# Moving transposes and projections between the slots of a pipelined attention kernel, with the products with values left in pairs

## The chip, the cores and the metric

The kernel runs on one core of a Trainium2 chip. The metric is the device time of one execution in microseconds (us). Before the change the median of three runs is 261.99 us (261.87 to 262.78).

## What is computed

Eight batches of 256 rows with 256 features pass a gated cross-attention layer and then a gated feed-forward part. Cut to what matters:

```python
x = x + tanh(g_xattn) * attention(layernorm(x), ctx, ctx)   # 16 heads of 16
y = layernorm(x)
gf = global_net(mean(y))                       # three small layers
out = y
for _ in range(3):
    tf = coupling_net(out)                     # four layers, gelu between
    coupling = 0.1 + adaptive_range * (0.7 * gf + 0.3 * tf - 0.5) * 2.0
    out = out + coupling * twist(out)          # quarters swapped, some negated
x = x + tanh(g_ffn) * out
```

## The kernel before

The engines run hand-ordered programs that meet through semaphores. There is no planner: the order in which each engine's code lists its work is the order in which it is done, and a wait holds all that is listed behind it on that engine.

The attention is a pipeline over batches in steps 1 to 9 (`run_steps`). In step s five stages work on five batches: A on batch s+1 (context and x are transposed, keys and queries projected), B on batch s-1 (scores whose row maxima are taken, values projected), C on batch s-2 (scores again with the maxima folded in, exponentials, products with values), D on batch s-3 (outputs transposed, normalised, projected and added to x), E on batch s-4 (the new state is transposed). Stage A is at work up to step 6, B up to step 8, C from step 2 to 9, D from step 3, E from step 4.

Each step has eight slots, j = 0 to 7. A slot of TensorE (PE) begins with `scores`: four products for maxima (L681) and four for exponentials (L689). It waits there for the reductions of the slot before (`max_bank_free`) and the exponentials of the slot before (`exp_bank_free`), two PSUM banks each. Behind the scores stand the slot's other blocks: products with values in pairs of slots (`times_value_pair`, L750) in slots 0, 2, 4 and 6, of which slot 0 does the last pair of the batch before; `transpose_outputs` (L777), `transpose_max` (L767), transposes of context, x, normed outputs and state (`transposes`, L640), and projections (`product`, L646).

ScalarE (ACT) takes two exponentials at the start of each slot (L1175) and then, in the order of `step`, the copies out of PSUM: `split_k` and `split_q` (L1069), `copy_values`, `copy_context`, `copy_x_t` (L1112), `copy_outputs`, `copy_normed`, `copy_max`, `copy_state` (L1163). VectorE (DVE) takes two maxima a slot (`max_of`, L1379) and then the low parts of what ACT split (`low_q` and `low_k`, L1427; `split_context`, `split_normed`), statistics, `norm_outputs`, `residual_sum`, and in some steps parts of the feed-forward weights (`split_w1`). GpSimd (POOL) normalises x and the state, SyncE (SP) issues loads and the copies that stack queries, keys and maxima for the scores.

Three PSUM banks, `misc[0]` to `misc[2]`, serve all blocks other than scores and products with values. `USES` lists for each bank who uses it and in which order within a step, with the semaphore that tells that the use before is over; `free_bank` waits for it. Before the change `misc[0]` has outputs' halves (o_a, o_b), normed outputs and the output projection y; `misc[1]` maxima of half 1, values, context, keys and state; `misc[2]` x, maxima of half 0 and queries.

In step 2 the output bias is multiplied (`output_bias`, L858) behind slot 7, and DVE's `prepare_gates` behind its slot 7 uses it together with `tanh_g`, which ACT makes behind its own slot 7 (L1240). In step 7 `copy_max` for half 0 issues two DMAs from ACT's own queue (L1142). In steps 8 and 9 `products` (L800) of the feed-forward part's first layer fill what stage A has left free; `split_hi` and `split_lo` prepare their operands. Behind step 9 a tail does the rest of the attention of the last batches, the global net, and the feed-forward cycles in twelve units.

## Time and profile before

| | |
|---|---|
| runs, median (lowest to highest) | 261.99 us (261.87 to 262.78) |
| the profiled execution | 261.96 us |
| its span, first to last instruction | 260.2 us |
| PE busy | 239.6 us, 92% |
| DVE busy | 192.8 us, 74% |
| ACT busy | 168.6 us, 65% |
| POOL busy | 125.9 us, 48% |
| mean granted TensorE clock | 0.99 of 2.4 GHz |

Busy time is the share in which an engine has an instruction at work. Matmuls overlap one another, so the length of a block of matmuls is read from the start of its first one to the start of the next block, and a start without a wait shows an engine that is held by its own work. The windows are cut at the starts of slot 0's scores: step 2 begins at 30.09 us, step 3 at 49.54, step 4 at 69.38, step 5 at 88.88, step 6 at 108.44, step 7 at 127.93, step 8 at 145.68, step 9 at 167.47, and the last pair of products with values begins at 188.47.

### The profile page before, as it was taken

The page shows a single profiled execution, that of the slowest core. Times are in us where ns is not written, and L with a number is a line of the kernel's source. Part 1 is how long each engine was busy: PE and PEld are TensorE (multiplying, and loading weights), DVE is VectorE, ACT ScalarE, POOL GpSimd, SP SyncE. Part 2 cuts the span into 40 slices and gives each one's busy share as a digit, 9 for nine tenths or more (in the row PEclk, how much of TensorE's full clock was granted, in tenths as well). Part 3 has the DMA queues.
Part 4 walks back from the last instruction along what each step waited for, and adds up shares of the span by engine and source line. Part 5 has one row for each costly group of instructions (what it writes and reads, how often), then busy time and mean ns, then how long its engine had stood idle before and what let it go on. Part 6 is the DMA issues. An engine that isn't in the chain of part 4 may idle for free.

```text
span 260.2 us, 5753 instructions
## 1 busy us (share of the span) xinstructions
PE 239.6 (92%) x1970; PEld 169.7 (65%) x1970; DVE 192.8 (74%) x478; ACT 168.6 (65%) x362; POOL 125.9 (48%) x194
## 2 busy tenths in 40 slices
PE   7789898999999999999998899999999898999970
PEld 7667665778678678678675567666675665566540
DVE  5589888689989989988986966821422439999876
ACT  2455476567667767767776767767684636765664
POOL 5999935903353343350250430093291799990012
PEclk9999999999999999999999999999999999999995
DMA  5974556254045044033033000000000000000044
GB/s 162 289 244 158 164 153 217 77 164 169 0 145 187 4 144 147 5 120 132 0 124 129 3 3 5 1 3 3 3 1 0 3 0 0 1 0 4 0 161 163
DMA packets 24726, 21.37 MB, mean 82 GB/s; under 512 B 3850, under 2 KB 24666, under 8 KB 24698
## 3 DMA queue, kind: packets, MB, share of 16 engines
q1 hardware_dynamic: 23126, 19.93, 23.4%
q10 hardware_dynamic: 1044, 0.93, 1.0%
q8 instruction: 16, 0.26, 0.4%
q0 software_dynamic: 528, 0.14, 0.4%
q14 instruction: 12, 0.10, 0.1%
HBM read 5.97 MB, written 2.10 MB: 31 GB/s over the span
## 4 chain that ended last, share of the span: by engine, by line
PE 67%; DVE 20%; ACT 4%; DVEq 3%; issue 3%; ACTq 1%; POOL 0%; POOLq 0%
PE bank L646 19%; PE bank L750 11%; PE bank L681 10%; PE bank L800 8%; PE bank L640 6%; PE bank L689 4%; DVE mixed L1607 4%; DVE neg_max L1379 3%; PE bank L777 3%; DVE x L1572 3%; PE bank L968 2%; PE bank L829 1%; DVE uv L1595 1%; PE bank L820 1%; DVEq L1604 1%
## 5 line engine op out<-in xcount | busy, mean ns | idle before, releaser
L1379 DVE TENSOR_REDUCE neg_max<-bank 128x2 f32<-128x512 f32 x128 | 82.0, 683 | 12.9 <-PE bank L681 12.6
L1175 ACT ACTIVATE probs<-bank 128x512 f32<-128x512 f32 x128 | 70.1, 604 | 19.0 <-PE bank L689 17.0
L681 PE MATMUL bank<-k_st,q_st 63*128 63x256 f32 x256 | 47.2, 309 | 3.3 <-ACT probs L1175 2.0
L689 PE MATMUL bank<-q_st,k_st 64*128 64x256 f32 x256 | 47.3, 311 | 0.0
L681 PEld LDWEIGHTS bank<-k_st,q_st 63*128 63x128 f32 x256 | 32.9, 185 | 17.8 <-issue 9.7
L513 POOL TENSOR_TENSOR var_eps<-mean_var_all,eps 128x2 f32<-128x2 f32 x8 | 1.6, 204 | 72.4 <-DVE mean_var_all L1422 72.4
L689 PEld LDWEIGHTS bank<-q_st,k_st 64*128 64x128 f32 x256 | 32.7, 185 | 2.5 <-issue 2.4
L750 PE MATMUL bank<-probs,v_sl 128*32 128x256 f32 x512 | 34.3, 385 | 0.0
L829 PE MATMUL bank<-v_sl,w_sb 128*128 128x512 f32 x48 | 23.6, 614 | 0.5 <-ACT v_sl L1077 0.5
L559 POOL TENSOR_SCALAR xr<-x,mean_var_all,rstd_all 128x256 f32<-128x256 f32 x16 | 22.4, 1405 | 0.0
L750 PEld LDWEIGHTS bank<-probs,v_sl 128*32 128x32 f32 x512 | 13.4, 109 | 10.0 <-ACT probs L1175 0.4
L528 POOL TENSOR_SCALAR xn<-x_in,mean_var,rstd 128x256 f32<-128x256 f32 x14 | 17.0, 1222 | 0.7
L550 POOL TENSOR_SCALAR x2n<-x,mean_var_all,rstd_all 128x256 f32<-128x256 f32 x14 | 17.0, 1224 | 0.7
L513 POOL TENSOR_TENSOR var_eps<-mean_var,eps 128x2 f32<-128x2 f32 x8 | 1.6, 194 | 32.6 <-DVE mean_var L1405 32.6
L564 POOL TENSOR_SCALAR tw<-xr 128x128 f32<-128x128 f32 x32 | 16.9, 550 | 0.7
L646 PE MATMUL bank<-x_t,wq_t 128*128 128x256 f32 x64 | 16.1, 392 | 0.9 <-ACT x_t L1112 0.9
L1084 ACT ACTIVATE probs<-bank,b_sb 128x512 f32<-128x512 f32 x12 | 8.2, 687 | 12.5 <-PE bank L829 12.5
L1077 ACT ACTIVATE v_sl<-bank,b_sb 128x512 f32<-128x512 f32 x24 | 15.2, 687 | 1.7 <-PE bank L820 1.5
L829 PEld LDWEIGHTS bank<-v_sl,w_sb 128*128 128x128 f32 x48 | 8.1, 189 | 9.9 <-issue 6.5
L646 PEld LDWEIGHTS bank<-x_t,wq_t 128*128 128x128 f32 x64 | 11.4, 189 | 3.3 <-DVE wq_t L1334 1.1
L1069 ACT ACTIVATE q_hi<-bank,bqk 128x256 fp32r<-128x256 f32 x16 | 6.8, 471 | 10.4 <-PE bank L646 8.6
L1317 DVE TENSOR_TENSOR ot_lo<-bank,ot_hi 128x512 fp32r<-128x512 f32 x8 | 5.4, 675 | 9.5 <-ACT ot_hi L1151 9.5
(203 smaller groups left out, 529.7 us busy)
## 6 DMA issues: line engine op xcount, KB each, us to landing
q_st<-q_hi SPq DMA_DIRECT2D x32, 128.0 KB, 2.1
k_st<-k_hi SPq DMA_DIRECT2D x30, 128.0 KB, 2.1
x_in<-in_x_dram SPq DMA_DIRECT2D x8, 256.0 KB, 3.1
c_in<-in_ctx_dram SPq DMA_DIRECT2D x8, 256.0 KB, 3.2
q_st<-q_lo SPq DMA_DIRECT2D x16, 128.0 KB, 2.2
k_st<-k_lo SPq DMA_DIRECT2D x16, 128.0 KB, 2.1
out_dram<-x SPq DMA_DIRECT2D x4, 256.0 KB, 2.2
out_dram<-x SPq DMA_DIRECT2D x7, 128.0 KB, 1.8
```

Source lines behind the costliest of these rows:

```text
L528: last = nc.gpsimd.tensor_scalar(xn[:, t, :], x_in[:, a.n(), t, :], mean_var[:, t, 0:1], rstd[:, t:t + 1], ALU.subtract, ALU.mult)
L550: last = nc.gpsimd.tensor_scalar(x2n[:, t, :], x2[:, d.n(), t, :], mean_all[:, d.n(), t:t + 1], rstd_all[:, d.n(), t:t + 1], ALU.subtract, ...
L559: last = nc.gpsimd.tensor_scalar(xr[:, b, t, :], x2[:, b, t, :], mean_all[:, b, t:t + 1], rstd_all[:, b, t:t + 1], ALU.subtract, ALU.mult)
L564: last = nc.gpsimd.tensor_scalar(tw[:, b, :, to * Q:(to + 1) * Q], xr[:, b, :, of * Q:(of + 1) * Q], factor, None, ALU.mult)
L646: last = nc.tensor.matmul(psum, lhs_t, rhs, start=(i == 0), stop=(i == len(pairs) - 1))
L681: return nc.tensor.matmul(psum[:, t * S:(t + 1) * S], q_st[b.ring][rows, j, t * P:(t + 1) * P], k_st[b.ring][rows, j, :], start=True, stop ...
L689: return nc.tensor.matmul(st_bank[e][:, i * S:(i + 1) * S], k_st[c.ring][rows, 2 * g + i, t * P:(t + 1) * P], q_st[c.ring][rows, 2 * g + i ...
L750: last = nc.tensor.matmul(pv_bank[SLOT * i:SLOT * (i + 1), g % 2 * S:(g % 2 + 1) * S], v_sl[:, c.u, t, 4 * g + i, :], probs[:, j % 4, 2 * ...
L800: last = nc.tensor.matmul(uv_psum(n)[:, :], x_part[p % 2][ci][:, k // TC, k % TC * P:(k % TC + 1) * P], w_part[:, ci, :], start=(i == 0), ...
L829: last = nc.tensor.matmul(l2_bank[:, :], w2_sb[:, ci, :], h1[n % 2][:, ci, :], start=(ci == 0), stop=(ci == C - 1))
L1175: nc.scalar.activation(probs[:, j % 4, 2 * e_row:2 * e_row + 2, :].rearrange("p i s -> p (i s)"), st_bank[e_row][:, :], ACT.Exp, scale=DK ...
L1379: nc.vector.tensor_reduce(neg_max[:, j // 4, i, j % 4, :], max_psum(b, j, i)[:, :].rearrange("p (t s) -> p t s", t=TC), AX.X, ALU.max, neg ...
```

## The change

The blocks of PE other than scores and products with values are dealt out to other slots, and the copies on ACT and the work on DVE follow. The pairs of products with values stay in slots 0, 2, 4 and 6.

| slot | PE before, behind the scores | PE after, behind the scores |
|---|---|---|
| 0 | pair, outputs half 0, maxima half 1 | pair |
| 1 | values, outputs half 1 | maxima half 1, values, context |
| 2 | pair, context | pair, outputs half 1, state |
| 3 | normed outputs, x | normed outputs, keys |
| 4 | pair, maxima half 0, keys | pair |
| 5 | output projection | maxima half 0, output projection (step 2: output bias) |
| 6 | pair, state | pair, outputs half 0 of the batch in stage C, x |
| 7 | queries | queries |

With this, `misc[0]` now serves maxima, outputs and normed outputs, `misc[1]` context, keys and x, `misc[2]` values, state, y and queries. `probs` has eight parts instead of four, so ACT's exponentials wait for products with values of the batch before and no longer for those of four slots before; some buffers share room (`rooms`) to make space. `split_hi(0)` moves from step 8 to the end of step 7 and `split_lo(0)` to slot 0 of step 8; first-layer products keep their number and move between slots of steps 8 and 9. The core of the diff:

```diff
+        USES = [
+            [("max1", "C", max_t_copied, 2, 2), ("o_b", "D", o_normed, 2, 2), ("o_nt", "D", ot_lo_done, 1, 1),
+             ("max0", "B", max_t_copied, 2, 1), ("o_a", "C", o_normed, 2, 1)],
+            [("c_t", "A", ct_lo_done, 1, 1), ("k", "A", k_lo_done, 2, 2), ("x_t", "A", x_t_copied, 1, 1)],
+            [("v", "B", v_done, 1, 1), ("x2_t", "E", state_ready, 2, 2), ("y", "D", x2_done, 1, 1), ("q", "A", q_lo_done, 2, 2)],
+        ]
+        TURNS = {(2, "c_t"): (k_lo_done, 2 * 3), (2, "v"): (q_lo_done, 2 * 3), (2, "max0"): (v_done, 2),
+                 (2, "q"): (max_t_copied, 3), (2, "o_a"): (wo_bv_added, 1), (TAIL, "x2_t"): (uv_done, TP), (TAIL, "y"): (ot_lo_done, B)}
...
-        FIRST_PRODUCTS = (2, 3, 4, 7)
+        FIRST_PRODUCTS = (2, 3, 6, 7)
+        SECOND_PRODUCTS = (1, 2, 3, 5)
...
@@ PE, step
-                    if j == 0:
-                        if d:
-                            if d.base == 0:
-                                pe.wait_ge(wo_bv_added, 1)
-                            transpose_outputs(st, d, 0)
+                    if j == 1:
                         if c:
                             transpose_max(st, c, 1, "max1")
-                    if j == 1:
                         if b and st.base > 1:
                             project_v(st, b, 0)
                             project_v(st, b, 1)
+                        if a and st.base > 1:
+                            transpose_context(st, a)
+                    if j == 2:
                         if d:
                             transpose_outputs(st, d, 1)
-                    if j == 2 and st.base == LAST:
-                        transpose_state(st, e)
-                    if j == 2 and a and st.base > 1:
-                        transpose_context(st, a)
+                        if e:
+                            transpose_state(st, e)
                     if j == 3:
                         if d:
                             transpose_normed(st, d)
                         if a and st.base > 1:
-                            transpose_x(st, a)
-                    if j == 4:
+                            project_k(st, a)
+                    if j == 5:
                         if b and st.base > 1:
                             transpose_max(st, b, 0, "max0")
+                        if d:
+                            project_y(st, d)
+                        if st.base == 2:
+                            output_bias()
+                    if j == 6:
+                        if c:
+                            transpose_outputs(st, c, 0)
                         if a and st.base > 1:
-                            project_k(st, a)
-                    if j == 5 and d:
-                        project_y(st, d)
-                    if j == 6 and e and st.base < LAST:
-                        transpose_state(st, e)
+                            transpose_x(st, a)
...
-                if st.base == 2:
-                    output_bias()
...
-            transpose_outputs(tail, last, 0)
...
@@ ACT, step
-                            if i == 0 and (c.base > 0 or j >= 4):
-                                act.wait_ge(pv_done, c.count(8, j - 3))
+                            if i == 0 and c.base > 0:
+                                act.wait_ge(pv_done, c.count(8, j - 7))
...
                     if j == 3:
                         if d:
                             copy_normed(d)
                         if a and st.base > 1:
-                            copy_x_t(a)
+                            split_k(a)
                     if j == 4:
+                        if e:
+                            copy_state(e, bank_for("x2_t", e))
                         if c:
                             copy_outputs(c, 0)
-                        if b and st.base > 1:
-                            copy_max(b, 0, "max0")
-                        if a and st.base > 1:
-                            split_k(a)
-                    if j == 7:
-                        if e and st.base < LAST:
-                            copy_state(e, misc[bank_of("x2_t")])
-                        if a and st.base > 1:
-                            split_q(a)
+                    if j == 5 and b and st.base > 1:
+                        copy_max(b, 0, "max0")
+                    if j == 6 and a and st.base > 1:
+                        copy_x_t(a)
+                    if j == 7 and a and st.base > 1:
+                        split_q(a)
+                    if j == 7 and st.base == B - 1:
+                        split_hi(0)
...
@@ DVE, step
-                    if j == 0 and d:
-                        norm_outputs(d, 0)
+                    if j == 0 and 2 < st.base < B:
+                        low_q(At(st.base))
...
-                    if j == 1 and 1 < st.base < B:
-                        if st.base == 2:
-                            dve.wait_ge(q_lo_done, 4)
+                    if j == 1 and st.base == 2:
+                        dve.wait_ge(q_lo_done, 4)
                         low_q(At(st.base))
-                    if j == 2 and d:
-                        norm_outputs(d, 1)
-                    if j == 4 and 1 < st.base and st.base + 2 < B:
+                    if j == 1 and 1 < st.base and st.base + 2 < B:
                         input_statistics(At(st.base + 2))
-                    if j == 3 and a and st.base > 1:
-                        split_context(a)
+                    if j == 2:
+                        if d:
+                            norm_outputs(d, 1)
+                        if a and st.base > 1:
+                            split_context(a)
...
+                    if j == 7 and c:
+                        norm_outputs(c, 0)
...
-                    if 3 <= st.base <= 6 and j == 5:
-                        split_w1(2 * (st.base - 3))
-                        split_w1(2 * (st.base - 3) + 1)
+                    if 3 <= st.base <= 6 and j in (1, 3):
+                        split_w1(2 * (st.base - 3) + j // 2)
-                    if st.base == B and j == 1:
+                    if st.base == B and j == 0:
                         split_lo(0)
```

## Rows read from the trace of the kernel before

**Rows 1.** The page, section 1 (busy us, share, instructions) and section 2's clock line:
```profile
PE 239.6 (92%) x1970; PEld 169.7 (65%) x1970; DVE 192.8 (74%) x478; ACT 168.6 (65%) x362; POOL 125.9 (48%) x194
...
PEclk9999999999999999999999999999999999999995
```

**Rows 2.** Windows of steps 2, 3, 5, 7, 8, 9: length, then busy us:
```profile
30.09:49.54 19.45, 17.74 (x163) 12.81 (x162) 14.83 (x34) 13.27 (x29) 11.99 (x22) 1.00 0.56 170
49.54:69.38 19.84, 19.53 (x195) 14.15 (x194) 18.45 (x41) 13.01 (x26) 5.86 (x8) 1.00 0.35 110
...
88.88:108.44 19.56, 19.56 (x200) 14.50 (x200) 17.70 (x42) 14.14 (x32) 8.06 (x10) 1.00 0.29 98
...
127.93:145.68 17.75, 16.01 (x171) 11.05 (x171) 14.19 (x32) 11.80 (x24) 4.73 (x6) 1.00 0.27 93
145.68:167.47 21.79, 21.37 (x194) 14.91 (x194) 16.69 (x35) 16.14 (x38) 4.72 (x6) 1.00 0.01 3
167.47:188.47 21.00, 20.61 (x162) 13.48 (x161) 6.05 (x18) 15.19 (x34) 10.78 (x15) 1.00 0.01 2
```

**Rows 3.** Timeline of PE, step 5 (start us, length, engine, line, operation, tiles, count):
```profile
88.88 0.38 PE L681 MATMUL bank<-k_st,q_st 63*128 63x256 f32 x1
...
89.55 1.07 PE L750 MATMUL bank<-probs,v_sl 128*32 128x256 f32 x16
90.56 0.66 PE L777 MATMUL bank<-ident,o_t 128*128 128x128 f32 x4
91.05 0.27 PE L767 MATMUL bank<-ident,max_parts 128*32 128x128 f32 x1
91.25 0.38 PE L681 MATMUL bank<-k_st,q_st 63*128 63x256 f32 x1
...
91.92 0.50 PE L646 MATMUL bank<-wkv_hi,ct_hi 128*128 128x256 f32 x2
...
93.44 0.60 PE L777 MATMUL bank<-ident,o_t 128*128 128x128 f32 x4
93.97 0.38 PE L681 MATMUL bank<-k_st,q_st 63*128 63x256 f32 x1
...
99.61 0.28 PE L767 MATMUL bank<-ident,max_parts 128*32 128x128 f32 x1
99.65 0.48 PE L646 MATMUL bank<-ct_hi,wkv_hi 128*128 128x256 f32 x2
...
101.26 0.39 PE L681 MATMUL bank<-k_st,q_st 63*128 63x256 f32 x1
```

**Rows 4.** Timeline of DVE, step 5, with the idle time before and its releaser:
```profile
91.88 1.28 DVE L1379 TENSOR_REDUCE neg_max<-bank 128x2 f32<-128x512 f32 x2
93.08 0.87 DVE L1427 SCALAR_TENSOR_TENSOR q_lo<-bank,bqk,q_hi 128x256 fp32r<-128x256 f32 x2
94.51 1.29 DVE L1379 TENSOR_REDUCE neg_max<-bank 128x2 f32<-128x512 f32 x2 [0.56 <-PE bank L681]
```

**Rows 5.** Timeline of ACT, step 5:
```profile
98.25 0.63 ACT L1112 COPY x_t<-bank 128x512 f32<-128x512 f32 x1
...
101.36 0.84 ACT L1069 ACTIVATE k_hi<-bank,bqk 128x256 fp32r<-128x256 f32 x2 [0.89 <-PE bank L646]
102.09 1.08 ACT L1175 ACTIVATE probs<-bank 128x512 f32<-128x512 f32 x2
...
107.34 0.39 ACT L1163 ACTIVATE x_in<-bank 128x256 f32<-128x256 f32 x1
...
107.96 0.22 ACT L1163 ACTIVATION_READ_ACCUMULATOR x_in<-bank 128x1 f32 x1
```

**Rows 6.** Timeline of DVE, slot 1 of step 2:
```profile
33.81 0.87 DVE L1427 SCALAR_TENSOR_TENSOR q_lo<-bank,bqk,q_hi 128x256 fp32r<-128x256 f32 x2
```

**Rows 7.** Timeline of ACT, end of step 2:
```profile
47.92 0.84 ACT L1069 ACTIVATE q_hi<-bank,bqk 128x256 fp32r<-128x256 f32 x2 [1.17 <-PE bank L646]
48.65 0.20 ACT L1240 ACTIVATE tanh_g<-scal 128x2 f32<-128x2 f32 x1
```

**Rows 8.** Timeline of ACT, step 7, the DMAs that it issues itself:
```profile
139.07 1.78 ACTq L1142 DMA_DIRECT2D q_st<-max_t  x2
```

More of the change, by code:

```diff
@@ L115, in build @@
         tw = place("tw", 4, [P, B, TC, D], FP32)
-        uv_2 = sb("uv_2", [P, TP, 2 * D])
+        rooms_at = -(-nc.sbuf_base // 32) * 32
+        sb("rooms", [P, 10, 2 * D])
+        room = lambda name, i, shape, dt: nc.alloc_sbuf_tensor_at(name, shape, dt, offset=rooms_at + i * 2 * D * 4)
+        wkv_hi, wkv_lo = (room(f"wkv_{part}", 2 * i, [P, 2, C, D], F32R) for i, part in enumerate(("hi", "lo")))
+        ct_hi, ct_lo = (room(f"ct_{part}", 4 + 2 * i, [P, 2, C, S], F32R) for i, part in enumerate(("hi", "lo")))
+        wq_t = room("wq_t", 8, [P, C, D], FP32)
+        x_t = room("x_t", 9, [P, C, S], FP32)
+        uv_2 = room("uv_2", 0, [P, TP, 2 * D], FP32)
+        uv_0 = [room(f"uv_0{k}", i, [P, 2 * D], FP32) for k, i in enumerate((4, 6, 8, 9))]
         ident = sb("ident", [P, P])
@@ L123, in build @@
         eps = sb("eps", [P, TC])
-        wkv_hi, wkv_lo = (sb(f"wkv_{part}", [P, 2, C, D], F32R) for part in ("hi", "lo"))
-        wq_t = sb("wq_t", [P, C, D])
         wo_hi, wo_lo = (sb(f"wo_{part}", [P, C, D], F32R) for part in ("hi", "lo"))
@@ L160, in build @@
         rstd = sb("rstd", [P, TC])
-        ct_hi, ct_lo = (sb(f"ct_{part}", [P, 2, C, S], F32R) for part in ("hi", "lo"))
         q_hi = sb("q_hi", [P, 2, C, S], F32R)
@@ L268, in free_bank @@
         def free_bank(pe, st, use):
-            m = bank_of(use)
-            order = USES[m]
+            turn = TURNS.get((st.base, use))
+            m, order = next((m, order) for m, order in enumerate(FIRST_USES if st.base < 2 else USES) if any(u[0] == use for u in order))
             i = [u[0] for u in order].index(use)
-            for back in range(1, 3 * len(order)):
+            if turn is not None:
+                pe.wait_ge(turn[0], turn[1])
+            for back in range(1, 3 * len(order) if turn is None else 0):
@@ L280, in free_bank, with order_batch @@
                     break
-                if at is not None:
-                    pe.wait_ge(signal, at.count(per, more))
-                    break
-            return misc[m]
+                pe.wait_ge(signal, at.count(per, more))
+                break
+            return bank_for(use, order_batch(st, use))
+        def order_batch(st, use):
+            return next(st.batch(u[1]) for order in USES for u in order if u[0] == use)
         def max_bank(at, use):
-            if use == "max1" and at.base == 0:
-                return pv_bank
```

101 lines of the change are left out of this document (53 added, 48 removed).

## Prediction

> **What bounds the kernel now.** I read the page first: TensorE is busy 92% of the span at full clock [rows 1]. The windows by step then show whether that is one limit or several. In step 5 (which stands for 4 to 6, 19.49 to 19.56 us each) PE is busy for the whole 19.56 us, while DVE has 17.70 and ACT 14.14 [rows 2]: there only two things move the time, less PE work or a new wait in PE's order. Step 7 is different: 1.74 of its 17.75 us are idle PE. Steps 8 and 9 have 0.4 us of idle each. Behind them a tail of 72 us, which the change hardly touches, moves along with whatever comes before it.
>
> The timeline of step 5 gives lengths, from one block's start to the next [rows 3]: scores of a slot 0.67, a pair of products with values 1.01, four transposes ahead of scores 0.53, values' projection 1.52, maxima's transpose 0.20 ahead of scores and 0.04 ahead of a projection, a twelve-product projection ahead of scores 1.61.
>
> **PE's own work.** No product is added or removed; blocks change neighbours. With these lengths the new slots 0 to 7 of a full step take 1.68, 2.76, 2.73, 2.69, 1.68, 2.32, 2.73 and 2.60 us (slot 1: 0.67+0.04+1.52+0.53; slot 5: 0.67+0.04+1.61; slots 2 and 6: 0.67+1.01 and eight transposes at 1.05, estimated as two times 0.53; slot 3: 0.67, transposes ahead of a projection 0.4, which is 0.53 less the 0.16 by which the maxima's transpose differs, 1.61; slot 0: 0.67+1.01, the pair taken as long ahead of scores as ahead of transposes; slot 7 as now). The sum is 19.19 against 19.5: -0.3 a step, because the small transposes now run into a projection instead of into scores.
>
> **What PE waits for in the new order.** Slots 0 and 4 shrink from 2.37 and 3.33 (1.68+0.04+1.61) to 1.68 us, but what DVE and ACT do in them doesn't. I lay the step out from t = 0 at slot 0's scores, and allow 0.1 us, an allowance of mine, from another engine's end to PE's start. Three waits come out.
> - Values' projection (slot 1). Its bank is now the one that the query's projection left in the slot before, so it waits for low_q. DVE's two reductions start 0.54 after the scores [rows 3, 4], low_q follows 1.20 behind their start and takes 0.87 [rows 4]: done at 2.6, PE at 2.7. PE would be there at 1.68+0.71 = 2.39: +0.35.
> - The output projection (slot 5) takes the bank that copy_state frees, and that copy is now in ACT's slot 4, behind split_k and two exps. Keys' projection ends when slot 4 starts; split_k holds ACT 0.73, the exps follow at 0.84, hold it 0.98 (two at 0.49, an estimate from their 1.08 with overlap), and copy_state takes 0.84 [rows 5]: done 2.66 after slot 4's start, PE 2.76. PE would be there after 1.68+0.67+0.04 = 2.39: +0.37. The maxima's transpose waits 0.12 for split_normed within this.
> - The query's projection (slot 7): x is transposed at the end of slot 6, so ACT's copy, 0.63 [rows 5], ends 0.74 after slot 7's start, PE goes on at 0.87 instead of 0.67: +0.20.
> Nothing PE does later in the step gets shorter by these, so they add: 0.92-0.3 = +0.6 us a step, +1.8 for steps 4 to 6. Bounds: -0.3 (no wait), and +1.1 (each wait 0.2 longer, as where a copy queues behind one more short instruction).
>
> What lies beside other work costs nothing. probs in eight parts takes away ACT's wait for earlier products, which no row shows as a loss. The maxima of half 1 leave slot 0 for slot 1, so store_max and SP's load_context, load_x and stack_keys behind it start some 1 us later, but the maxima are used in slot 4 at t = 9.9 and the stacks a step later. POOL's normalisation waits longer for xn's buffer and keeps over half a step of slack; POOL is busy 8 of 19.6 us [rows 2].
>
> **The other steps**, laid out alike:
> - Step 2: values' projection now also waits for low_q of batch 2, which DVE ends at 34.68 [rows 6]; scores started at 30.09, so it starts at 4.7. Then projection and context 2.07, slot 2 1.68, slot 3 0.67+1.61 and a wait of 0.55 for ct_lo, slot 4 1.68, slot 5 with the output bias 2.65, slot 6 2.7, slot 7 2.8: 21.1 against 19.45 [rows 2], +1.7. Of it 0.5 are transposes that used to stand in step 3. Bounds +0.9 and +2.2.
> - Step 3: prepare_gates waits on DVE for tanh_g, which ACT does after split_q. Now it hides behind the bias product at the step's end; that product moves to slot 5, so step 3 starts before tanh_g is there. tanh comes 0.84 into step 3 and takes 0.20 [rows 7], gates and split_max follow, the reductions start at 1.7, slot 1's scores wait 0.8 and values' projection 1.5 in all. Unobstructed 18.7 (no state transposes), with 0.5 of small waits 20.7 against 19.84: +0.9. Bounds -0.5 (gates hidden after all) and +1.3.
> - Step 7: ACT itself issues two DMAs, 1.78 us [rows 8], behind the maxima's copy. That moves from slot 4 to slot 5, so it delays slot 6's exps instead of slot 5's. PE work is 15.0 (19.2 less the context, keys', x and query's blocks of 4.6, plus 0.4 for handovers); with waits for values 0.35, for the reductions ahead of slot 4 0.4, output projection 0.2, exps of slots 6 and 7 1.0: 17.0 against 17.75, -0.8. Bounds -2.0 and +0.3.
> - Step 8: DVE comes 1.6 us late out of step 7 and ACT does split_hi first, so slot 1's scores wait 1.1; slots 4 and 5 repeat the output wait. 22.8 against 21.79: +1.0. Bounds 0 and +1.5.
> - Step 9 up to the last pair: ACT's copies of products hold up the exps that slots 1 and 5 need, copy_state ends late for the output projection, and split_lo(2) for slot 6's products: waits of 0.35, 0.35, 0.4 and 0.45 against PE work of 20.6 [rows 2]; 22.2 against 21.00, +1.2. It has taken 0.5 of transposes from the tail, which starts layer 1 that much sooner: net +0.7, bounds -0.3 and +1.3.
>
> **Sum.** 1.7+0.9+1.8-0.8+1.0+0.7 = +5.3. The profiled execution took 261.96 us (span 260.2 and 1.8 around it), the median of the runs is 261.99, so they are the same. Forecast: 261.96+5.3 = 267.3 us.
>
> **Rivals.**
> - *PE's fewer handovers win (faster).* If DVE's low_q and ACT's copy_state end before PE needs them, the -0.3 a step stays: 5 steps at -0.3, step 7 loses its idle 1.7 us down to 0.7, the rest as now: about 259.5 us. It decides at t = 2.3 for low_q and at 2.3 after slot 4's start for copy_state; both ends come out 0.3 to 0.4 later, by rows without a gap in them. For it speaks the weight loads: PEld is busy 14.50 of step 5's 19.56 us [rows 2]. The Trainium skill (Trainium Kernel Development and Optimization, section Best Practices) says that the distance to the limit is judged by the busy share of weight loads and not by that of matmuls; by that rule up to 5 us a step (19.56-14.50, an estimate) would be open to a better order, where by the matmul row none is. Chance 0.07.
> - *Waits and savings cancel (no change).* The late part (steps 7 to 9) comes out at its lower bounds, -2.3, step 2 and step 3 at +0.4 together, and steps 4 to 6 at +0.2 each: about 261 to 263 us. Against it: step 2's wait rests on a row of DVE that the change doesn't move. Chance 0.08.
> - *DVE becomes the bound.* Its 17.70 us of step 5 leave 1.9. In slots 0, 4, 6 and 7 it has 2.2 to 2.5 us of work for 1.7 to 2.7 of PE. If it falls behind over slots 6, 7 and 0 (statistics, the outputs' norm, maxima, low_q in a row), each full step waits some 1 us more: four steps, 271 to 272 us. Chance 0.12.
> The forecast has 0.73.
>
> **How the numbers follow.** All lower bounds together give 259.1, all upper ones 271.9; the steps are separate, so they don't fall together. 264.0 to 271.0 holds the forecast's own spread and most of the third rival, and leaves out the first two. About 0.5% (1.3 us) is what a measurement of this kernel can tell from no change. Slower by more than that: forecast, third rival, 0.85; within 0.08; faster 0.07.
>
> **What would show it.** In the windows by step: 21.1, 20.7, three times 20.1, 17.0, 22.8. In the steady steps PE's idle time should be named by DVE q_lo ahead of values' projection, ACT x_in ahead of the output projection and ACT x_t ahead of the query's, 0.2 to 0.4 each. If steps 4 to 6 take 19.2 with a full PE, the first rival holds; if their waits are for neg_max, the third. The prediction is wrong altogether if PE's idle time of steps 4 to 6 stays near zero.

## The result, and the profile after

The changed kernel takes 268.88 us (median; 268.27 to 269.4) against 262.25 of the kernel before on the same chip: 1.025 times as long, with an interval of 1.0232 to 1.0268. The profiled execution took 268.91 us with a span of 267.1. Executions more than 1.5% above the fastest of the same kernel count as slow and are left out of all medians, ranges and ratios here (two of eight of one kernel below). In the code after the change the lines have moved: maxima's scores are L710, scores for exponentials L718, pairs with values L779, transposes L669, projections L675, transposes of maxima L794; on DVE the maxima are L1400 and low_q L1448; on ACT exponentials are L1196, copy_state L1184, copy_x_t L1133.

The page, section 1 and section 2's clock line, against [rows 1]:

```profile
PE 242.1 (91%) x1970; PEld 171.4 (64%) x1970; DVE 192.3 (72%) x478; ACT 166.0 (62%) x362; POOL 126.7 (47%) x194
...
PEclk9999979999999999999999999999999999999995
```

The same 1970 products and transposes keep PE busy 2.5 us longer (239.6 before), and the clock line has a 7 where the line before had none but 9 until the end. The windows of steps 2 to 9 (the last ends at the last pair), against [rows 2]; columns are length, then busy us of PE, PEld, DVE, ACT and POOL, granted clock, DMA share, GB/s:

```profile
30.46:53.10 22.64, 19.34 (x168) 14.48 (x168) 15.98 (x37) 12.32 (x26) 7.75 (x14) 0.92 0.48 145
53.10:74.01 20.91, 19.85 (x196) 14.28 (x195) 17.62 (x43) 13.57 (x29) 10.09 (x18) 1.00 0.33 105
74.01:94.37 20.36, 20.15 (x199) 14.71 (x199) 17.91 (x46) 14.00 (x32) 8.04 (x12) 1.00 0.32 107
94.37:114.38 20.01, 19.99 (x199) 14.77 (x199) 17.80 (x42) 13.83 (x32) 8.11 (x12) 1.00 0.29 95
114.38:134.37 19.99, 19.98 (x200) 14.74 (x199) 17.09 (x38) 13.83 (x32) 5.00 (x8) 1.00 0.24 83
134.37:151.61 17.24, 16.00 (x173) 11.07 (x172) 13.67 (x28) 11.83 (x29) 4.62 (x6) 1.00 0.28 96
151.61:173.97 22.36, 21.43 (x195) 15.01 (x196) 17.34 (x38) 14.97 (x34) 5.47 (x6) 1.00 0.01 3
173.97:195.88 21.91, 20.54 (x163) 13.48 (x162) 5.86 (x18) 14.84 (x32) 10.79 (x15) 1.00 0.01 2
```

The loss sits in step 2 (22.64 against 19.45), then in steps 3 to 6 (0.4 to 1.1 us each), 8 and 9; step 7 gains 0.5. From the last pair to the end it is 71.2 us (267.1 less 195.88) against 71.7. In step 2 alone the granted clock is not 1.00. Four windows within its slot 1 and up to the end of slot 2's scores and first pair:

```profile
33.24:35.10 1.86, 0.00 (x1) 0.00 (x0) 1.86 (x5) 0.56 (x2) 1.86 (x4) 0.99 0.39 69
35.10:37.83 2.73, 2.73 (x12) 2.73 (x13) 0.86 (x4) 0.00 (x0) 1.01 (x3) 0.50 0.21 29
37.83:38.67 0.84, 0.84 (x5) 0.66 (x4) 0.00 (x0) 0.59 (x1) 0.00 (x0) 0.62 1.02 345
38.67:40.35 1.68, 1.68 (x26) 0.96 (x26) 1.14 (x2) 1.10 (x3) 0.00 (x0) 1.00 1.10 379
```

First, behind an earlier wait of 0.84 us for an exponential at the start of slot 1, PE stands idle for 1.86 us, while values' projection waits for DVE's low_q of batch 2. Then the projection's twelve products run at a granted clock of 0.50, which is 1.2 of 2.4 GHz, and take 2.73 us; the four transposes of the context behind them take 0.84. The trace has the half clock from 35.05 to 38.46 us, and the full one from there to 260.3. In step 5 the same two blocks take 1.54 and 0.53, as the next rows show.

The timeline of PE in slots 1, 5 and 7 of step 5 (start, length, engine, line, tiles, count), against [rows 3]:

```profile
96.04 0.38 PE L710 MATMUL bank<-k_st,q_st 63*128 63x256 f32 x1
...
96.43 0.35 PE L710 MATMUL bank<-k_st,q_st 63*128 63x256 f32 x1
...
96.86 0.29 PE L794 MATMUL bank<-ident,max_parts 128*32 128x128 f32 x1
97.15 0.51 PE L675 MATMUL bank<-wkv_hi,ct_hi 128*128 128x256 f32 x2
...
98.69 0.60 PE L669 MATMUL bank<-ident,c_in 128*128 128x128 f32 x4
99.22 0.38 PE L710 MATMUL bank<-k_st,q_st 63*128 63x256 f32 x1
...
106.93 0.28 PE L718 MATMUL bank<-q_st,k_st 64*128 64x256 f32 x1
107.21 0.27 PE L794 MATMUL bank<-ident,max_parts 128*32 128x128 f32 x1
107.43 0.48 PE L675 MATMUL bank<-wo_hi,ot_hi 128*128 128x256 f32 x2
...
112.46 1.99 PE L675 MATMUL bank<-x_t,wq_t 128*128 128x256 f32 x8
```

DVE's rows, and then ACT's, that end just ahead of those starts:

```profile
95.03 1.28 DVE L1400 TENSOR_REDUCE neg_max<-bank 128x2 f32<-128x512 f32 x2
96.23 0.87 DVE L1448 SCALAR_TENSOR_TENSOR q_lo<-bank,bqk,q_hi 128x256 fp32r<-128x256 f32 x2
...
106.38 0.68 DVE L1335 TENSOR_TENSOR ot_lo<-bank,ot_hi 128x512 fp32r<-128x512 f32 x1
```

```profile
107.05 0.24 ACT L1184 ACTIVATION_READ_ACCUMULATOR x_in<-bank 128x1 f32 x1
...
111.82 0.59 ACT L1133 COPY x_t<-bank 128x512 f32<-128x512 f32 x1 [1.14 <-PE bank L669]
```

Each end has a start of PE's some 0.05 to 0.15 us behind it: the reductions at 96.31 the second half of slot 1's scores (96.43), low_q at 97.10 values' projection (97.15), ot_lo at 107.06 the maxima's transpose (107.21), copy_state at 107.29 the output projection (107.43), x_t at 112.41 the query's projection (112.46). The busy column doesn't show this: PE is busy 19.99 of 20.01 us, because the last product of a block, as recorded, reaches to the start of the next block (96.86 and 0.29 end at 97.15). These waits have to be read from starts: from the maxima's transpose to the projection behind it 0.29 us here, 0.04 in [rows 3].

### The profile page after: what moved, and what is told of

It reads as the page before. It is cut to its first block, busy times and chain, and to the rows that moved or that the text cites. A ratio compares the mean times of both kernels' runs of the same rounds, so it can differ in the third digit from the quotient of the medians.

```text
span 267.1 us, 5749 instructions
## 1 busy us (share of the span) xinstructions
PE 242.1 (91%) x1970; PEld 171.4 (64%) x1970; DVE 192.3 (72%) x478; ACT 166.0 (62%) x362; POOL 126.7 (47%) x194
## 4 chain that ended last, share of the span: by engine, by line
PE 60%; DVE 23%; ACT 5%; DVEq 4%; issue 3%; DMA 1%; ACTq 1%
PE bank L675 19%; PE bank L710 9%; PE bank L779 8%; PE bank L826 8%; PE bank L669 5%; DVE neg_max L1400 5%; DVE mixed L1630 4%; PE bank L718 4%; PE bank L804 3%; DVE x L1595 2%; DMA x<-in_L_xattn_Wq_dram 1%; PE bank L855 1%; ACT probs L1196 1%; PE bank L794 1%; DVE q_lo L1448 1%
## 5 line engine op out<-in xcount | busy, mean ns | idle before, releaser
L1400 DVE TENSOR_REDUCE neg_max<-bank 128x2 f32<-128x512 f32 x128 | 82.0, 683 | 17.4 <-PE bank L710 17.1
L1196 ACT ACTIVATE probs<-bank 128x512 f32<-128x512 f32 x128 | 70.3, 605 | 16.9 <-PE bank L718 16.8
L710 PE MATMUL bank<-k_st,q_st 63*128 63x256 f32 x256 | 47.8, 311 | 3.6 <-DVE neg_max L1400 2.2
L718 PE MATMUL bank<-q_st,k_st 64*128 64x256 f32 x256 | 48.1, 313 | 0.6 <-ACT probs L1196 0.6
L710 PEld LDWEIGHTS bank<-k_st,q_st 63*128 63x128 f32 x256 | 33.2, 185 | 21.1 <-DVE neg_max L1400 10.7
L718 PEld LDWEIGHTS bank<-q_st,k_st 64*128 64x128 f32 x256 | 33.0, 185 | 3.8 <-issue 2.2
L779 PE MATMUL bank<-probs,v_sl 128*32 128x256 f32 x512 | 34.3, 385 | 0.0
L779 PEld LDWEIGHTS bank<-probs,v_sl 128*32 128x32 f32 x512 | 13.3, 109 | 10.0 <-ACT probs L1196 0.4
L579 POOL TENSOR_SCALAR x2n<-x,mean_var_all,rstd_all 128x256 f32<-128x256 f32 x14 | 17.7, 1276 | 0.7
L675 PE MATMUL bank<-x_t,wq_t 128*128 128x256 f32 x64 | 16.1, 392 | 1.0 <-ACT x_t L1133 0.9
L1455 DVE RECIPROCAL rden<-bank 128x16 f32<-128x16 f32 x16 | 3.9, 242 | 14.0 <-PE bank L804 14.0
L675 PEld LDWEIGHTS bank<-x_t,wq_t 128*128 128x128 f32 x64 | 11.4, 189 | 3.7 <-DVE wq_t L1352 1.1
L1178 ACT COPY v_sl<-bank 128x512 f32<-128x512 f32 x8 | 4.7, 586 | 12.0 <-PE bank L675 12.0
```

The source lines that it names most:

```text
L579: last = nc.gpsimd.tensor_scalar(x2n[:, t, :], x2[:, d.n(), t, :], mean_all[:, d.n(), t:t + 1], rstd_all[:, d.n(), t:t + 1], ALU.subtract, ...
L675: last = nc.tensor.matmul(psum, lhs_t, rhs, start=(i == 0), stop=(i == len(pairs) - 1))
L710: return nc.tensor.matmul(psum[:, t * S:(t + 1) * S], q_st[b.ring][rows, j, t * P:(t + 1) * P], k_st[b.ring][rows, j, :], start=True, stop ...
L718: return nc.tensor.matmul(st_bank[e][:, i * S:(i + 1) * S], k_st[c.ring][rows, 2 * g + i, t * P:(t + 1) * P], q_st[c.ring][rows, 2 * g + i ...
L779: last = nc.tensor.matmul(pv_bank[SLOT * i:SLOT * (i + 1), g % 2 * S:(g % 2 + 1) * S], v_sl[:, c.u, t, 4 * g + i, :], probs[:, j, 2 * (i % ...
L1196: nc.scalar.activation(probs[:, j, 2 * e_row:2 * e_row + 2, :].rearrange("p i s -> p (i s)"), st_bank[e_row][:, :], ACT.Exp, scale=DK ** - ...
```

## The experiments

All times below are medians; each ratio is that of the mean time to the mean of the kernel before on the same chip. Executions of one kernel here differ by more than those of the kernel before, and with them the mean granted clock that is listed for each (of the changed kernel: 0.984 at 268.27 us, 0.978 at 269.40). Where a kernel's steps are given, they are those of its profiled execution.

**TensorE kept busy in step 2's wait.**

```diff
                             transpose_max(st, c, 1, "max1")
+                        if st.base == 2:
+                            pe.wait_ge(k_lo_done, 2 * 3)
+                            for _ in range(14):
+                                nc.tensor.transpose(misc[1][:, 0:P], ident[:, :], ident[:, :])
```

> In step 2, slot 1, fourteen transposes of the identity into a free bank are added, between the maxima's transpose and the wait for low_q: work that nobody uses. TensorE is busy while it waits. Theory (the granted clock fell from 1.0 to 0.5 at 35.05 us because TensorE stood idle for 1.86 us, and that cost some 1.5 us in the projection and transposes behind it): the values' projection still starts at about 35.1 us, but the clock stays at 1.0, the projection takes 1.5 instead of 2.73 us, step 2 takes 21.1 to 21.4 instead of 22.6 us and the time falls by 1.2 to 1.5 us, to 267.5. Rival (the clock fell for another reason, or its half level is hidden behind VectorE's next results): the step stays at 22.4 us or more and the time within 0.4 us of 268.9, or above by what the added transposes hold up.

267.36 us (267.27 to 267.75), ratio 1.0198 (1.0185 to 1.0212). The window of step 2, and the timeline of PE where the 1.86 us of idle time were:

```profile
30.30:51.44 21.14, 19.47 (x181) 14.52 (x180) 16.00 (x37) 12.32 (x26) 7.76 (x14) 1.00 0.52 156
```

```profile
32.97 1.75 PE L940 MATMUL bank<-ident 128*128 128x128 f32 x14
34.95 0.50 PE L675 MATMUL bank<-wkv_hi,ct_hi 128*128 128x256 f32 x2 [0.23 <-DVE q_lo L1452]
...
36.48 0.60 PE L669 MATMUL bank<-ident,c_in 128*128 128x128 f32 x4
```

The projection starts as late as before, 4.65 us into the step (34.95 less 30.30; 35.10 less 30.46 is 4.64), but takes 1.53 us (34.95 to 36.48) instead of 2.73. Step 2 is 21.14 us instead of 22.64, and the time falls by 1.5. The theory holds: what the wait cost beyond its own length was the clock. Work that nobody uses made the kernel faster.

**low_q of batch 2 ahead of the reductions.** In DVE's step 2 the call moves from slot 1 to slot 0.

```diff
                         low_k(At(2))
+                        dve.wait_ge(q_lo_done, 4)
+                        low_q(At(2))
...
-                    if j == 1 and st.base == 2:
-                        dve.wait_ge(q_lo_done, 4)
-                        low_q(At(st.base))
```

> In step 2 VectorE does low_q(2), which values' projection waits for, in slot 0 right behind low_k(2), instead of in slot 1 behind two reductions and the other work. Theory (step 2's loss is this one wait of 1.86 us, and the half clock it brings): TensorE's idle time falls to about 0.7 us, the clock stays at 1.0, values' projection takes 1.5 us, step 2 takes about 20.0 instead of 22.6 us and the time falls by about 2.6 us, to 266.3. Rival (the reductions that now come later hold up scores and exps by as much as low_q came earlier): the clock stays up, but the step takes 21 us or more, and the time is 267.3, as with the added transposes.

267.89 us (266.09 to 268.26), ratio 1.02 (1.0174 to 1.0226). The windows of step 2, of PE's idle stretch and of 2.1 us behind it:

```profile
30.96:52.42 21.46, 19.36 (x167) 14.36 (x166) 15.97 (x37) 12.32 (x26) 7.73 (x14) 0.92 0.50 154
33.75:34.41 0.66, 0.00 (x0) 0.00 (x0) 0.66 (x3) 0.55 (x2) 0.66 (x2) 1.00 0.49 93
34.41:36.50 2.09, 2.09 (x11) 2.09 (x12) 2.01 (x6) 0.00 (x0) 1.26 (x3) 0.59 0.24 32
```

Half of the theory missed. The wait fell from 1.86 to 0.66 us as forecast, and step 2 got 1.2 us shorter, but the clock fell all the same, from 34.80 to 38.21. Two of the six executions, at 266.09 and 266.36 us with a mean clock of 0.988 and 0.992, come to the 266.3 that was forecast; the others have 0.982 or 0.983 and 267.58 us and more. In the kernel with all the single edits (below), which has the same waits and in its profiled execution the full clock, step 2 takes 19.86 us, so the forecast of 20.0 holds but for the clock. The half clock still came behind these shorter waits, by the mean clocks in most executions but not in all, and filling the wait with work was the surer cure.

**prepare_gates later.**

```diff
+                    if st.base == 3 and j == 3:
+                        prepare_gates()
                     if j == 4 and d:
                         split_normed(d)
...
-                if st.base == 2:
-                    prepare_gates()
```

> VectorE's prepare_gates, which waits for ScalarE's tanh_g, moves from the head of step 3 to its slot 3, ahead of split_normed. Theory (at the head of step 3 it holds up VectorE's maxima, and TensorE waits some 0.7 us in slot 1): step 3 takes about 20.2 instead of 20.9 us and the time falls by about 0.7 us, to 268.2. Rival (slot 1 of step 3 waits for low_q anyway, which stands behind the reductions, as in the steps after it): step 3 stays within 0.2 us of 20.9.

268.98 us (267.86 to 269.06), ratio 1.0245 (1.0226 to 1.0265): no difference. Its windows of steps 2 and 3:

```profile
30.54:53.62 23.08, 20.37 (x169) 15.04 (x168) 16.10 (x37) 12.32 (x26) 7.78 (x14) 0.85 0.48 143
53.62:74.05 20.43, 19.70 (x195) 14.25 (x194) 18.50 (x43) 13.53 (x29) 10.05 (x18) 1.00 0.34 107
```

Step 3 is 0.48 us shorter, two thirds of what the theory gave; the wait of 0.67 us in its slot 1 is gone. Slots 0 and 1 together gain more, 1.13 us (5.85 before the edit, 4.72 with it), but slots 4 and 5, behind the gates' new place, are 0.67 longer. Step 2, in which nothing was edited, is 0.44 us longer: here the half clock lasted from 34.20 to 41.03. The time alone would have said that the gates cost nothing.

**Context's transposes first.** From step 3 on, in slot 1:

```diff
+                        if a and st.base > 2:
+                            transpose_context(st, a)
                         if b and st.base > 1:
                             project_v(st, b, 0)
                             project_v(st, b, 1)
-                        if a and st.base > 1:
+                        if a and st.base == 2:
                             transpose_context(st, a)
```

> From step 3 on, slot 1 does the context's transposes ahead of the values' projection, so TensorE has 0.53 us of other work while VectorE ends low_q. Theory (values' projection waits for the bank that low_q frees, about 0.3 us a step): steps 3 to 6 get 0.2 to 0.3 us shorter each, the time falls by about 1.0 us, from 268.9 to 267.9, and TensorE's idle time named by q_lo ahead of the projection is gone but for step 2. Rival (the wait only moves, as VectorE's ct_lo and the next reductions come out late instead): steps 4 to 6 stay at 20.0 to 20.4 us, the time within 0.3 us of 268.9.

268.01 us (266.96 to 268.23), ratio 1.021 (1.019 to 1.023). Windows of steps 3 and 5:

```profile
53.49:74.07 20.58, 19.58 (x195) 14.25 (x194) 17.54 (x44) 13.47 (x29) 10.10 (x18) 1.00 0.34 107
...
94.12:113.86 19.74, 19.74 (x200) 14.71 (x199) 17.73 (x42) 13.74 (x32) 8.14 (x12) 1.00 0.30 96
```

Steps 3 to 6 are 0.33, 0.31, 0.27 and 0.26 us shorter, 1.17 in all: the wait for low_q is worth that, and it doesn't move on. The median falls by 0.87.

**copy_state ahead of split_k.** On ACT, from slot 4 (behind its exponentials) to the end of slot 3.

```diff
+                        if e:
+                            copy_state(e, bank_for("x2_t", e))
                         if a and st.base > 1:
                             split_k(a)
                     if j == 4:
-                        if e:
-                            copy_state(e, bank_for("x2_t", e))
```

> ScalarE's copy_state is issued at the end of slot 3, ahead of split_k, instead of behind slot 4's exps. Theory (the output projection of slot 5 waits for the bank that this copy frees): the wait falls from the copy's 0.15 to 0.25 us to what split_normed leaves, about 0.1; steps 4 to 9 get about 0.15 to 0.2 us shorter each, the time falls by about 1 us to 267.9. Rival (split_k is late instead and holds up VectorE's low_k and slot 4's exps by the copy's 0.6 us): steps the same or longer, 268.9 to 270.5 us.

268.75 us (267.96 to 268.91), ratio 1.024 (1.0224 to 1.0257). PE, slot 5 of step 5:

```profile
106.97 0.27 PE L794 MATMUL bank<-ident,max_parts 128*32 128x128 f32 x1
107.09 0.48 PE L675 MATMUL bank<-wo_hi,ot_hi 128*128 128x256 f32 x2
```

The output projection now starts 0.12 us behind the maxima's transpose (107.09 less 106.97) instead of 0.22 (107.43 less 107.21). Steps 4 to 6 gain 0.1 us each and steps 7 to 9 nothing, a third of the theory; the time can't show it. The theory had the place right and the size wrong: the copy was late, but split_normed (ot_lo) and the scores ahead were nearly as late.

**All the single edits together**, with x's transposes ahead of the outputs' in slot 6 as well:

```diff
                     if j == 6:
-                        if c:
-                            transpose_outputs(st, c, 0)
                         if a and st.base > 1:
                             transpose_x(st, a)
+                        if c:
+                            transpose_outputs(st, c, 0)
```

> All the single edits together: context's transposes ahead of values' projection, copy_state ahead of split_k, x's transposes ahead of the outputs' in slot 6, low_q(2) early, prepare_gates late. Theory (the kernel after is slower by these waits, each on TensorE's path): the parts add up, -1.2 for the context, -0.3 for the state, -0.3 for x, -0.5 for the gates, and -2.6 for step 2 with the clock: -4.9, the time is 264.0 us, full steps 19.5 us. Rival (they overlap, or VectorE's load is the bound behind them): full steps stay above 19.8 us and the time above 265.5.

265.19 us (264.37 to 266.26), ratio 1.0122 (1.0098 to 1.0146). Windows of steps 2 and 5 of the execution at 264.45 us:

```profile
30.39:50.25 19.86, 17.75 (x167) 13.02 (x166) 15.91 (x36) 12.41 (x26) 8.09 (x14) 1.00 0.55 166
90.67:110.24 19.57, 19.57 (x200) 14.70 (x199) 17.71 (x42) 13.84 (x32) 8.15 (x11) 1.00 0.29 97
```

At full clock the total comes near the one expected (264.45 against 264.0); the median lies between it and the 265.5 of the rival. Step 2 is 19.86, steps 5 and 6 are 19.57 and 19.56, and slot 7 is 2.60 us instead of 2.67, which is what x's copy cost. Step 3 is 20.41: the gates and the context together return 0.50 us there and not the 0.81 of their single runs. Steps 5 and 6 are then as long as before the change [rows 2]: taking these waits away gives back what was lost there, and not the 0.3 us that were to be saved, for slots 1 and 5 of step 5 still take 2.93 and 2.61 us, against 2.75 and 2.29 in the next kernel.

**Products with values four at a time.** Slot 4 takes the pairs of slots 2 and 4, slot 0 of the next step those of slots 6 and 0; the tail gets two.

```diff
                     if j == 0 and d:
+                        times_value_pair(d, 4)
                         times_value_pair(d, 6)
-                    if j in (2, 4, 6) and c:
-                        times_value_pair(c, j - 2)
+                    if j == 4 and c:
+                        times_value_pair(c, 0)
+                        times_value_pair(c, 2)
...
+            times_value_pair(last, 4)
             times_value_pair(last, 6)
```

> Products with values go four pairs' halves at a time into slots 0 and 4, and none into slots 2 and 6: slots 0 and 4 take about 2.7 us of TensorE's work instead of 1.67, slots 2 and 6 about 1.7 instead of 2.7. Theory (the waits of the full steps come from short slots 0 and 4, in which VectorE and ScalarE have more than 1.67 us to do): the waits for low_q and copy_state are gone, scores of slots 1 and 5 take 0.46 us again, and steps 4 to 6 take 19.2 us, or up to 19.7 where ct_lo, now due 1 us earlier after slot 2's scores, holds up keys' projection; the time is 266.0 to 267.5, with step 2's loss of some 3 us still in it. Rival (the waits belong to the order of the banks, not to the lengths of the slots): steps 4 to 6 stay at 20.0 us or more and the time at 268.9 or above.

267.28 us (266.15 to 269.81), ratio 1.0204 (1.0169 to 1.024). The window of step 5, and then rows of its timeline of PE:

```profile
94.94:114.35 19.41, 19.04 (x199) 14.61 (x199) 17.70 (x41) 14.14 (x32) 8.14 (x10) 1.00 0.30 98
```

```profile
98.14 0.28 PE L794 MATMUL bank<-ident,max_parts 128*32 128x128 f32 x1
98.18 0.49 PE L675 MATMUL bank<-wkv_hi,ct_hi 128*128 128x256 f32 x2
...
102.82 0.63 PE L669 MATMUL bank<-ident,o_n 128*128 128x128 f32 x4 [0.17 <-DVE o_n L1462]
```

The waits of slots 1 and 5 are gone without any of them being edited: the projection follows the maxima's transpose after 0.04 us, slot 1 takes 2.75 instead of 3.18 and slot 5 2.29 instead of 2.71. So the short slots 0 and 4 were their cause, and not the order of the banks alone, which is the same here. Behind slots 2 and 6, which are short now, two others come up, 0.17 us for DVE's normed outputs in slot 3 and 0.20 in slot 7 for the residual sum, whose bank the query's projection takes: 19.41 and not 19.2. The time shows less of the gain than the steps, because in this execution the clock fell three times (34.87 to 38.28, 41.69 to 45.11 and 150.92 to 154.33).

**The last two together**, products four at a time and all the single edits, with the diffs above:

> The single edits and the products four at a time in slots 0 and 4 together. Theory (short slots 0 and 4 and step 2's wait are what the change costs): full steps 19.2 us, a third of a microsecond below those of the kernel before, step 2 at 20 us, the time 261.5 to 263.0. Rival (VectorE, with 17.7 us of work a step, takes the place of the waits in the shorter slots 2 and 6): full steps 19.7 us or more and the time above 264.

264.76 us (262.11 to 265.00), ratio 1.0074 (1.0047 to 1.0102). The steps are as forecast but for 0.2 to 0.3 us (19.41 in step 5, 20.32 in step 2); the time isn't, except in the one execution at 262.11 with a mean clock of 0.988. In the profiled one the clock is at half from 185.25 to 188.66, behind 1.50 us of idle PE in step 9, where the first layer's products now stand in a slot without pairs and wait for split_lo.

**split_hi and split_lo of the first layer later**, on the changed kernel:

```diff
-                    if j == 7 and st.base == B - 1:
-                        split_hi(0)
...
                     if j == 0:
+                        if st.base == B:
+                            split_hi(0)
...
-                    if st.base == B and j == 0:
+                    if st.base == B and j == 1:
                         split_lo(0)
```

> ScalarE's split_hi(0) moves from the end of step 7 to slot 0 of step 8, behind its exps, and VectorE's split_lo(0) from slot 0 to slot 1. Theory (ScalarE's split ahead of slot 0's exps holds up the scores of step 8's first two slots, where TensorE is idle 0.80 and 0.69 us): both waits fall to 0.3 us or less, step 8 takes about 21.6 instead of 22.4 us and the time falls by about 0.8 us, to 268.1. Rival (VectorE comes late out of step 7 anyway, so the scores wait for its maxima instead, and slot 2's products for the later split_lo): step 8 stays at 22.2 us or more and the time within 0.3 us of 268.9.

269.53 us (267.97 to 270.01), ratio 1.0265 (1.0241 to 1.029). PE at the starts of slots 0 and 1 of step 8:

```profile
151.84 0.35 PE L710 MATMUL bank<-k_st,q_st 63*128 63x256 f32 x1 [0.80 <-DVE neg_max L1400]
...
154.42 0.38 PE L710 MATMUL bank<-k_st,q_st 63*128 63x256 f32 x1 [0.69 <-DVE neg_max L1400]
```

Both waits are as long as without the edit, 0.80 and 0.69 us, and step 8 is 22.27 instead of 22.36. The rival holds as far as ACT's split goes, which lies beside these waits. That DVE comes late out of step 7 (residual sum and statistics stand ahead of its maxima) is read from the trace, as no run moved that work. The first wait isn't new: the kernel before has 0.74 us for DVE's maxima at the start of its step 8, and none at slot 1.

**Work added in the waits that are left.** To the single edits and the products four at a time, three kernels add in turn: one pair back into slot 6 of the last step, and four transposes of the identity in step 2's wait (in the place where the first experiment has fourteen); the later split; and eleven more such transposes, four in step 2 ahead of keys' projection and seven at the turn from step 7 to step 8. The first and the last of these edits:

```diff
+                    if j == 6 and st.base == LAST:
+                        times_value_pair(c, 4)
...
+                        if st.base == 2:
+                            pe.wait_ge(v_done, 2)
+                            for _ in range(4):
+                                nc.tensor.transpose(misc[2][:, 0:P], ident[:, :], ident[:, :])
...
+                    if st.base == B - 1 and j >= 6:
+                        for _ in range(10 - j):
+                            nc.tensor.transpose(misc[1][:, 0:P], ident[:, :], ident[:, :])
```

> The single edits and the products four at a time, as before, but in the last step two of the last batch's pairs stay apart (one in slot 6, where TensorE was idle for 1.50 us, one behind the step), and four transposes of the identity fill step 2's wait. Theory (that idle stretch and the half clock that came behind it in step 9 are all that is lost there): the time falls by 1.0 us for the idle stretch, and by up to 1.5 us in the executions where the clock fell behind it; every execution comes out at 261 to 262 us, and so at or a little below the kernel before. Rival (the clock falls for the waits elsewhere too, or the pair in slot 6 delays what comes behind): 263 to 265 us, as without it.

262.47 us (261.06 to 263.81), ratio 1.0005 (0.9989 to 1.0022). Not every execution comes out at 261 to 262 us as the theory had it. In the profiled execution the clock fell from 147.10 to 150.52, in step 8:

```profile
145.78:167.97 22.19, 22.19 (x194) 15.72 (x195) 16.99 (x36) 15.03 (x34) 5.47 (x6) 0.92 0.01 3
```

> The same, with split_hi(0) and split_lo(0) later as in the single edit. Theory (ScalarE's split costs TensorE 0.9 and 0.6 us at the turn from step 7 to step 8): another 0.6 to 0.8 us less, 260.3 to 261.3 us, faster than the kernel before. Rival (the scores wait for VectorE's maxima there): no difference from the same kernel without it.

262.11 us (260.75 to 263.98), ratio 0.999 (0.9971 to 1.0009). With the later split nothing is gained that this measurement can tell, so the rival holds; the lowest executions, 260.75 and 260.91 us, have mean clocks of 0.990 and 0.989, the highest 0.978.

> The kernel of the last expectation with eleven more transposes of the identity, which nobody uses, where TensorE waits anyway: four in step 2 ahead of keys' projection, four and three ahead of the scores of the last slot of step 7 and the first of step 8. Theory (the executions at 262 us and above are those in which the granted clock falls to a half behind these waits, and at full clock all the time the kernel takes 260.8 to 261.1 us): TensorE is busy there, the clock stays at 1.0 in most executions, the median is 260.8 to 261.3 us and faster than the kernel before by 0.4 to 0.6%. Rival (the clock falls for the sum of the waits or for something else than an idle TensorE, or the added transposes hold up what comes behind): 262 us or more, as without them.

261.30 us (260.83 to 261.40), ratio 0.9956 (0.9943 to 0.9969): 0.4% faster than the kernel before, little, but the interval leaves 1 out. The theory holds, and all six executions lie within 0.6 us. Windows of steps 2, 5 and 8:

```profile
30.70:51.00 20.30, 17.93 (x160) 13.49 (x160) 16.03 (x36) 12.44 (x26) 8.12 (x14) 1.00 0.53 162
90.07:109.48 19.41, 19.05 (x199) 14.65 (x199) 17.70 (x41) 14.04 (x32) 8.17 (x10) 1.00 0.29 98
145.83:166.68 20.85, 20.85 (x195) 15.11 (x196) 17.42 (x36) 15.03 (x34) 5.59 (x6) 1.00 0.01 3
```

Step 8, whose code is the same in all three kernels but for the later split and the transposes ahead of it, takes 20.85 us at full clock and 22.19 with the half clock in it.

## Why the prediction came out as it did

The profiled execution took 268.91 us where 267.3 was forecast: the sign and the range hold, and the sum is 1.6 us short. Term by term:

- **Step 2** (21.1 forecast, 22.64 measured) is the step that failed. The wait was right: values' projection stands behind low_q of batch 2. What stood behind the wait was priced at lengths from a stretch at full clock; the runs showed the two blocks at 2.73 and 0.84 us instead of 1.53 and 0.53, 1.5 us in all. With TensorE kept busy the step takes 21.14, so the mechanism was right and its price lacked the clock. The text had nothing for the clock, and the trace of before couldn't show it: there the clock never fell before 254.7 us [rows 1].
- **Step 3** (20.7; measured 20.91). prepare_gates behind tanh_g was named as the cause, and moving it shortened slots 0 and 1 by 1.13 us; 0.67 came back in slots 4 and 5, so that it returned 0.48 of the 1.07 lost. Putting the context first returned 0.33 by itself, and both together 0.50.
- **Steps 4 to 6** (20.1 each; measured 20.36, 20.01 and 19.99). The sum is right to 0.1, its parts less so. Values' projection: 0.35 forecast (its own terms give 0.32), 0.25 of wait measured (0.29 less the 0.04 of a block that doesn't wait), and 0.17 that were not foreseen: slot 1's scores take 0.82 us (96.04 to 96.86) instead of the 0.67 of [rows 3], and their second half starts 0.12 behind the end of DVE's reductions. Output projection: 0.37 forecast with copy_state as the cause; slot 5 is 0.42 longer than where nothing waits (2.71 against 2.29), but only 0.10 of it went when copy_state came early. Most of the rest is the scores again (0.15) and split_normed (0.08), read from the starts and not tried. The query's projection: 0.20 forecast, 0.07 measured. The -0.3 of PE's own work is there: 20.01 less 0.42, 0.42 and 0.07 leaves 19.10, where 19.19 was worked out (slot 3's own terms give 2.65 and not 2.69).
- **Step 7** (17.0; 17.24) and **step 9** with the tail (22.2 and -0.5; 21.91 and -0.5) hold within 0.3 us as sums; no run tried their parts. Step 7's parts fit less well: its longest wait in the trace, 0.80 us for DVE's maxima at its end, stands in no term of step 7, and 1.0 was put down to exponentials.
- **Step 8** (22.8; 22.36). Of its two causes the trace names DVE's lateness (0.69 us ahead of slot 1, where 1.1 was forecast); ACT's split_hi, named beside it, costs nothing, as its own run shows.
- Another 0.37 us lie ahead of step 2 (30.46 against 30.09), where the kernels shown here start it anywhere from 30.2 to 31.0.

Step 4 is 0.35 us longer than step 5, in slots 0 and 1. DVE's rows of step 4 show why, though no run moved this work:

```profile
74.33 0.27 DVE L1373 TENSOR_SCALAR gw_rep<-ones,gw_col 64x128 f32<-64x128 f32 x1
...
74.72 0.15 DVE L1411 CAST max_parts<-neg_max 128x16 fp32r<-128x16 f32 x1
...
75.04 1.28 DVE L1400 TENSOR_REDUCE neg_max<-bank 128x2 f32<-128x512 f32 x2
```

Four short instructions of prepare_ffn (from 74.33 to the next work at 74.72) stand ahead of slot 0's reductions, which start 1.03 us into step 4 (75.04 less 74.01) and 0.66 into step 5 (95.03 less 94.37). They stood there before the change too, when step 4 took 19.50 us and step 5 19.56: slot 0, then 2.37 us long, hid them.

Of the rivals, "handovers win" needed low_q and copy_state in time. The first was late by 0.25 us; taking the waits away brought the steps back to 19.57, and only longer slots 0 and 4 brought them to 19.41. The Trainium skill's rule (Trainium Kernel Development and Optimization, Best Practices) that distance to the limit is judged by the busy share of weight loads (and by MFU, the share of peak arithmetic) would by the first have left over 5 us a step open (14.77 of 20.01 are loads). In these runs no order came near that: at 19.41 us a step with 14.65 of loads, PE has matmuls at work for 19.05. DVE doesn't become the bound of the full steps (17.80 of 20.01 us are busy), as the third rival had it, but a part of their waits is for its maxima: in the scores of slots 1 and 5, and at the turn to step 8.

One of the signs by which the prediction was to be judged was badly chosen. It said that it is wrong altogether if PE's idle time of steps 4 to 6 stays near zero. That idle time is 0.02 us in step 5, and no wait of steps 4 to 6 is long enough to be named in the list of waits; yet the steps are longer by waits at the places that were forecast, as the starts show and as the edits took away. The row of weight loads names two of the three: 0.2 us each for q_lo and x_t in step 5, beside 0.8 for DVE's maxima.

## What to carry to other kernels

A slot that is made shorter for the bound engine is not shorter for the engines that feed it: lay out what they do in it, and let the slots in which they have most to do be those in which the bound engine has most to do. Where TensorE gets a new wait, price what follows it at the half clock too, or give it other work to do in the wait. When a kernel's executions scatter by more than the edit is worth, compare steps of equal granted clock, since the time alone can hide a gain.

## What was not expected of the hardware

TensorE's granted clock fell to half behind an idle stretch of 1.86 us in the changed kernel, and behind one of 0.66 us in the kernel with low_q early, each with another of 0.84 ahead of it; with all the single edits, which leave the 0.66 and the 0.84, the profiled execution kept the full clock. The half clock lasted from 35.05 to 38.46 in the changed kernel's profiled execution and from 34.20 to 41.03 in another whose code up to there was the same, so the kernel alone doesn't set how long. Such a stretch cost 1.3 to 1.9 us where it could be compared (step 2: 22.64 and 23.08 against 21.14; step 8: 22.19 against 20.85). The Trainium skill (TensorE: Matmul & The Clock Gate, Part 1: The HAM clock gate) says that "the default state is throttled, and activity releases the throttle". The runs agree: with unused transposes of the identity in the waits the last kernel's profiled execution kept 1.00 up to 252.9 us, and its executions lie within 0.6 us of each other.
